# Three interleaved chains on one core: new orders of their pieces, and separate orders for the two stretches with two chains

## The chip, the core and the metric

The kernel runs on one core of a Trainium2 chip. The engines that matter are TensorE (PE, matmuls and transposes, results in PSUM), VectorE (DVE), ScalarE (ACT, functions and copies), GpSimd (POOL) and SyncE (SP, which issues the DMAs). Each engine works through its own list of instructions in order; they meet through semaphores alone. The metric is the device time of one execution in microseconds (us); a time given for a kernel is the median of its runs.

## The reference

The input is `x` of 128 sequences by 64 positions by 128 features, with a context of the same shape, two arrays of integers and a mask. Two decoder layers follow, each block added to the residual and fed by a layer norm:

```
x = x + L0_attn(layernorm(x), ...)      # Mamba-2 block (conv, scan over 64 positions, gate) and an MLP
x = x + L0_xattn(layernorm(x), ctx, pointers, ids, ...)   # window of 3 context rows per position
x = x + L0_ffn(layernorm(x), ...)       # ternary weights, 8-bit activations, gelu
x = x + L1_attn(layernorm(x), ...)      # causal attention, conv over positions, attention again
x = x + L1_xattn(layernorm(x), ctx, mask, ...)            # 16 heads over the context
x = x + L1_ffn(layernorm(x), ...)       # 8 experts, the best 2 of them weighted
```

## The kernel before

**Tiling.** The 128 sequences are cut into 16 groups of 8. A group is 512 rows, held as 4 tiles of 128 rows. All weights are loaded and prepared once, in a setup of some 50 us. `program` writes the instructions of each engine itself, with every wait on a semaphore.

**Three chains.** The work of a group is cut into three chains that run after each other. `chain_a` is layer 0: the norm of `x` (A00), the projections (A03), conv taps (A04), the scan as matmuls (A07 to A11), gate and output (A12, A13), the MLP (A14 to A16), the pointer attention (A17 to A26) and the ternary feed-forward (A27 to A32). `chain_b` is layer 1's causal attention: norm and projections (B00 to B03), a first round of attention over 4 tiles (B04 to B06), the convolution (C0, B12, B13), a second round (B14 to B16). In one tile of a round PE computes scores (B04, B14), VectorE their maxima, PE turns these (B05, L1686), ACT copies them, PE computes the shifted scores (L1693, L1703), ACT takes exp, PE weighs the values (B06, B16, L1735) and VectorE divides (`cx`, L1043 and L1045). `chain_c` is the rest: output projection (C1, L1747), norms (B20, E00), cross attention (B21 to B26), its output (C2, L1747 again), the gates (E01 to E05) and the experts X0 to X8 (up: L1840 to L1842; hid on ACT L1406 and VectorE L1184; down: L1868; weighted sum on VectorE: L1197). Chain A has its own PSUM banks (`PA`), B has `PB`, C has `PC`.

**Pieces and lists.** In the code of each engine a chain is a generator that yields the name of its next piece. `interleave` takes a string such as "BABAC..." and at each letter lets that chain put its next piece into the engine's list. Within a chain the order never changes; the string alone decides how the three are mixed, on each engine for itself. `ORDER` holds one string for each of the four engines.

**Stages.** All engines run the same stages: `chain_a(0)` alone; a stretch with A of group 1 and B of group 0; a loop of 14 trips with A of group i, B of group i-1 and C of group i-2; a stretch with B of the last group and C of the one before; the last `chain_c` alone. The two stretches with two chains ("fill" and "drain" here) use the loop's strings: letters of the missing chain are skipped. An engine that waits in one chain's piece holds back the pieces of the other chains that stand behind it.

Of the kernel before, what the change touches and what calls it, by code (L numbers as in the profile page):

```python
# [43 lines left out]
ORDER = {  # L44
    "pool": "BACBAABAAAACCAAA",
    "vector": ("BABACBCABACBAAAABCBAACABAABCACCBACABACCCBBCCCAABACBABBCBCCCBCCACACACBCBACBCABCACCABCAACBAC"
               "AAAACACACAACABCA"),
    "scalar": ("CBABAAAAABCABABCBBAACBCCBCCAABBACCCBBACCAAAABBCCBCBACBBBBABACBACBCCAACABABCCBBCAACAACABBAA"
               "CAAA"),
    "tensor": ("CBCBAABACBABACBBBACBCABCACBACBABBCBACBCBCBACBABCAACBBACBCCBBCACBBACBBBACBCCABABCCCCBCCBABA"  # L50
               "BBCCBCBCBCAAABACACBCBCCCAAABAACAAA"),
}
# [35 lines left out]
def program(nc, a, out, groups=GROUPS):  # L88
    ctx = ExitStack()
    with ctx:  # L90
# [405 lines left out]
        def _(pool):  # L496
# [118 lines left out]
        def _(v):  # L615
# [597 lines left out]
        def _(act):  # L1213
# [203 lines left out]
        def _(pe):  # L1417
# [489 lines left out]
```

## Time and profile before

| | us |
|---|---|
| median of 3 runs | 2731.47 (2727.26 to 2738.57) |
| the profiled execution | 2727.68 |
| its span, first to last instruction | 2725.6 |
| chain A alone, group 0 | 107.7 |
| fill (A of group 1, B of group 0) | 149.0 |
| 14 trips of the loop | 2170.5 |
| drain (B of group 15, C of group 14) | 144.0 |
| chain C alone, group 15 | 102.7 |

The stages are cut where VectorE starts the first instruction of each. TensorE's granted clock over the whole span is 0.859 of full speed.

How to read the profile: the page lists the busy time of each engine and the chain of work that ended last, followed back from the last instruction. "issue" is time in which an engine waited for nothing that the profile shows. The table of windows gives busy times and the granted clock of chosen stretches. The timeline lists instructions in order of time; in square brackets stands how long the engine had been idle before, and what ended that.

### The profile page before, as it was taken

Reading aid. Unit: us, or ns where it says so; the run is one execution under the profiler, and the core shown is the slowest. Engines: PE = TensorE matmul, PEld = TensorE weight load, DVE = VectorE, ACT = ScalarE, POOL = GpSimd, SP = SyncE. Lnnn points to the kernel's source line nnn. Section 1 sums busy time; section 2 is a strip of 40 time slices with the busy share of each in tenths; the row PEclk is TensorE's granted clock in tenths of the full one; section 3 lists DMA queues with packets and bytes.
Section 4 is the critical chain, followed back from the end, with each engine's and each line's share of the span. In section 5 each row is a group of like instructions: output and inputs, shape, how many; then the busy total and the mean of one; then the engine's idle time right before and its main releaser. Section 6 shows DMA issues by size and latency. Waiting matters only on the chain.

```text
span 2725.6 us, 76547 instructions
## 1 busy us (share of the span) xinstructions
PE 2254.2 (83%) x30410; PEld 1697.5 (62%) x30410; DVE 1897.1 (70%) x6077; ACT 1146.9 (42%) x2019; POOL 423.5 (16%) x706
## 2 busy tenths in 40 slices
PE   2557788888989888998988898898988889897877
PEld 1335566666657676666667676666766676666655
DVE  4364668777777867677777867777786877776454
ACT  1242443544454453445454454445444354444221
POOL 2120201112120201212120111212120111210000
PEclk9767689897998989798988979898998989798677
DMA  4000000000000000000000000000000000000000
GB/s 103 7 5 7 1 14 6 8 8 6 14 6 14 6 14 6 2 14 6 14 6 14 6 8 8 6 14 6 14 6 14 6 8 8 6 4 5 4 5 5
DMA packets 64090, 27.95 MB, mean 10 GB/s; under 512 B 32600, under 2 KB 62624, under 8 KB 63728
## 3 DMA queue, kind: packets, MB, share of 16 engines
q1 hardware_dynamic: 57120, 20.88, 3.0%
q8 instruction: 266, 4.36, 0.7%
q10 hardware_dynamic: 6608, 1.92, 0.3%
q14 instruction: 96, 0.79, 0.1%
HBM read 18.60 MB, written 4.19 MB: 8 GB/s over the span
## 4 chain that ended last, share of the span: by engine, by line
issue 38%; PE 34%; DVE 16%; POOL 6%; ACT 3%; SPq 1%; POOLq 0%; DVEq 0%; ACTq 0%; DMA 0%
PE PC L1868 7%; PE PB L1735 3%; PE PC L1840 2%; DVE acc L1197 2%; PE PC L1842 2%; PE PC L1841 2%; DVE nmx L1023 1%; PE PB L1703 1%; DVE bh L1071 1%; PE PB L1644 1%; PE PB L1693 1%; DVE amx L977 1%; PE PA L1587 1%; PE PB L1680 1%; POOL rs L519 1%
## 5 line engine op out<-in xcount | busy, mean ns | idle before, releaser
L1868 PE MATMUL PC<-mw,room_hidden 128*128 128x128 f32 x2048 | 258.3, 280 | 21.5 <-DVE acc L1197 19.4
L1868 PEld LDWEIGHTS PC<-mw,room_hidden 128*128 128x128 f32 x2048 | 245.4, 194 | 46.1 <-issue 32.9
L1023 DVE TENSOR_REDUCE nmx<-PB 128x16 f32<-128x1024 f32 x128 | 156.3, 1221 | 90.9 <-PE PB L1680 89.7
L1349 ACT ACTIVATE room_turn<-PB 128x512 f32<-128x512 f32 x256 | 139.0, 595 | 152.8 <-PE PB L1703 152.3
L519 POOL TENSOR_TENSOR rs<-var,mhalf 128x8 f32<-128x8 f32 (+1 forms) x64 | 75.5, 1180 | 689.4 <-DVE var L859 372.6
L1197 DVE SCALAR_TENSOR_TENSOR acc<-PC,cwt,acc 128x128 f32<-128x128 f32 x512 | 143.7, 343 | 55.2 <-PE PC L1868 55.1
L1735 PE MATMUL PB<-Vx,room_turn 128*64 128x18 f32 x4096 | 163.0, 225 | 10.5 <-ACT room_turn L1349 9.6
L1735 PEld LDWEIGHTS PB<-Vx,room_turn 128*64 128x64 f32 x4096 | 151.8, 156 | 31.4 <-ACT room_turn L1349 18.1
L1345 ACT ACTIVATE shift<-PB 16x256 bf16<-16x256 bf16 x128 | 48.0, 375 | 270.9 <-PE PB L1686 269.8
L1043 DVE RECIPROCAL rc<-PB 128x16 f32<-128x16 f32 x128 | 32.5, 254 | 166.1 <-PE PB L1735 166.1
L1406 ACT ACTIVATE room_hidden<-PC,mb 128x512 f32<-128x512 f32 x128 | 87.2, 681 | 87.7 <-PE PC L1842 87.7
L1680 PEld LDWEIGHTS PB<-room_keys 32*64 32x64 f16 x4096 | 69.7, 108 | 77.2 <-issue 58.2
L1671 PE MATMUL PB<-causalb,identb 128*128 128x512 bf16 x256 | 81.4, 401 | 40.2 <-ACT room_keys L1237 27.5
L1387 ACT ACTIVATE room_prob<-room_prob 128x512 f32<-128x512 f32 x128 | 78.7, 630 | 74.4 <-DVE room_prob L1105 74.4
L1693 PE MATMUL PB<-shift,pick 80*128 80x256 bf16 x512 | 92.0, 310 | 18.8 <-ACT shift L1345 18.8
L1703 PE MATMUL PB<-room_keys 32*64 32x64 f16 x4096 | 102.0, 208 | 4.7
L1703 PEld LDWEIGHTS PB<-room_keys 32*64 32x64 f16 x4096 | 72.0, 115 | 53.5 <-issue 33.8
L1096 DVE TENSOR_TENSOR room_prob<-PC,maskE 128x512 f32<-128x512 f32 x128 | 87.4, 683 | 24.3 <-PE PC L1797 24.0
L1680 PE MATMUL PB<-room_keys 32*64 32x64 f16 x4096 | 98.6, 199 | 4.6
L1808 PE MATMUL PC<-ident,room_prob 128*128 128x128 f32 x512 | 97.9, 354 | 3.9 <-DVE room_prob L1096 2.3
L1840 PE MATMUL PC<-bhh,mw1h 128*128 128x512 f16 x256 | 100.5, 392 | 0.3 <-DVE bhl L1135 0.3
L1184 DVE TENSOR_SCALAR room_hidden<-PC,mb 128x512 f32<-128x512 f32 x128 | 95.1, 743 | 8.1 <-PE PC L1842 8.1
(363 smaller groups left out, 5480.2 us busy)
## 6 DMA issues: line engine op xcount, KB each, us to landing
xin<-in_x_dram SPq DMA_DIRECT2D x16, 256.0 KB, 3.6
ctxn<-in_ctx_dram SPq DMA_DIRECT2D x16, 256.0 KB, 2.8
out_dram<-acc SPq DMA_DIRECT2D x16, 256.0 KB, 3.2
idsb<-in_itok_BxS_dram SPq DMA_DIRECT2D x32, 64.0 KB, 2.9
maskE<-in_mask_Bx1xSxS_ff_dram SPq DMA_DIRECT2D x16, 128.0 KB, 3.6
room_seg<-in_L_ffn_W_dram SPq DMA_DIRECT2D x1, 1024.0 KB, 8.2
w_in<-in_L_attn_W_in_dram SPq DMA_DIRECT2D x1, 274.0 KB, 2.8
w1m<-in_L_attn_mlp_w_dram ACTq DMA_DIRECT2D x1, 256.0 KB, 5.3
```

The source lines that it names most:

```text
L519: pool.tensor_tensor(dst, src, mhalf[:, 0:k], ALU.pow).then_inc(sig(done), 1)
L1023: v.tensor_reduce(nmx[:, t % 2, :], PB[:, :, :].rearrange("p k (a s) -> p (k a) s", s=S), AX.X, ALU.max, negate=True).then_inc(sig("shift_ ...
L1184: v.tensor_scalar(hid[:, e % 2, 1, :], PC[:, 1, :], mb1[:, 2 * e + 1:2 * e + 2], 0.0, ALU.add, ALU.max).then_inc(sig("hid_dve"), 1)
L1197: ins = v.scalar_tensor_tensor(acc[:, t, :], PC[:, 2, t * P:t * P + P], cwt[:, t, e - 1:e], acc[:, t, :], ALU.mult, ALU.add)
L1349: act.activation(PT[:, t % 2, q, :, :].rearrange("p a s -> p (a s)"), PB[:, q, :], ACT.Exp).then_inc(sig("PT_ready"), 1)
L1680: ins = mm(PB[S * b:S * b + S, j % 2, at:at + S], augT[rows_, t, 0, c_, S * b:S * b + S], augT[rows_, t, 1, c_, S * b:S * b + S], start=Fa ...
L1693: mm(PB[:, j % 2, at:at + 256], pick[:, j, :], shift[:, t % 2, :], start=(j < 2), stop=False, skip_group_check=True)
L1703: ins = mm(PB[S * h2:S * h2 + S, j % 2, at:at + S], augT[rows_, t, 1, 2 * cc + h2, S * b:S * b + S], augT[rows_, t, 0, 2 * cc + h2, S * b: ...
L1735: ins = mm(dst[S * b:S * b + S, VW * a_:VW * a_ + VW], src[:, t % 2, j % 2, 2 * (j // 2) + cc, S * b:S * b + S], vals[:, 2 * t + b, a_, :] ...
L1808: ins = tr(PC[:, q, P * a_:P * a_ + P], Pr[:, t % 2, q, 2 * a_:2 * a_ + 2, :].rearrange("p h s -> p (h s)"), ident[:, :])
L1840: mm(PC[:, c_, :], hi, bhh[:, :], start=True, stop=False)
L1868: ins = mm(PC[:, 2, tile(t)], hid[:, e % 2, c_, tile(t)], mw2[:, 2 * e + c_, :], start=(c_ == 0), stop=(c_ == 1))
```

## The change

Only strings and their use change. The four strings of the loop become four others with the same letters: on GpSimd 10 A, 3 B, 3 C; on VectorE 41, 26, 39; on ScalarE 36, 30, 28; on TensorE 36, 45, 43. Eight strings are added, four for fill (with A and B alone) and four for drain (B and C alone), with the same numbers of letters for the chains that they hold. In each engine's code the two stretches take these instead of the loop's string.

```
 ORDER = {
-    "pool": "BACBAABAAAACCAAA",
-    "vector": ("BABACBCABACBAAAABCBAACABAABCACCBACABACCCBBCCCAABACBABBCBCCCBCCACACACBCBACBCABCACCABCAACBAC"
-               "AAAACACACAACABCA"),
-    "scalar": ("CBABAAAAABCABABCBBAACBCCBCCAABBACCCBBACCAAAABBCCBCBACBBBBABACBACBCCAACABABCCBBCAACAACABBAA"
-               "CAAA"),
-    "tensor": ("CBCBAABACBABACBBBACBCABCACBACBABBCBACBCBCBACBABCAACBBACBCCBBCACBBACBBBACBCCABABCCCCBCCBABA"
-               "BBCCBCBCBCAAABACACBCBCCCAAABAACAAA"),
+    "pool": "BAACBAAABAACCAAA",
+    "vector": ("BACBAACBBBACAAABACBCAAAABABCACBCCAABACCCBCBCCAABCACABBBCCBCBCCCBACBAACCCBACBCAACABCCBAAACC"
+               "AAAAACACABAACCAC"),
+    "scalar": ("CBABAAAACBABBAACABBCACCBBACCABBACCCBBACCAAABABCCCBBCBABBABBCABACBCACBACABCACBBCACACBAAABAA"
+               "ACAA"),
+    "tensor": ("CCBABBABACAABCBBCBCAABBCCABACBABBCBACBCCBBACABCCBAABBACBCCBCBCCABBABBBCACBBCBACBCACBBCCBCB"
+               "ACABCCBCBABAACACABCBCBACAACCAAAAAC"),
+    "fill_pool": "BAAABBAAAAAAA",
+    "fill_vector": "BABAABBABAABAABAAABAABABABAABBABAABABBBBAABABAAABABAAAAAAAAAAABBAAB",
+    "fill_scalar": "BABAABAABBAABBAAABBAABBABBAAAAABBBBAABBBBBAAAABBABBAABAAAABAAAABBA",
+    "fill_tensor": ("BBABABAABABBBBABAABABABBBBABBABABAABBABABBBABBABBBAABBBBBBAABBAAABAABBBAAAAABAABAB"),
+    "drain_pool": "BCCBBC",
+    "drain_vector": "BBCCBCBBBCCBCCCBCBCCBCBCCCBBCCBCCBBCBCBCCBCCCCBCBCCCBCCBCCBCBCCCB",
+    "drain_scalar": "CBBBCBBCBCBCCCCBBCCCBBCCBBCCBCBCBCBBBCBBBCCCCBBCBCBCBCBCBB",
+    "drain_tensor": ("CCBBBCBBCCBCBBCCBCBCBCBCCBBBBCCBCBBCBCCBBCBCBCBCCBBCBBBCCCCBCBCBCBCBCBCBCBCBCBCBCBCCBBCB"),
 }
...
             alone(chain_a(0))
-            interleave(ORDER["tensor"], {"A": chain_a(1), "B": chain_b(0)})
+            interleave(ORDER["fill_tensor"], {"A": chain_a(1), "B": chain_b(0)})
             with pe.Fori(2, groups) as i:
                 interleave(ORDER["tensor"], {"A": chain_a(i), "B": chain_b(i - 1), "C": chain_c(i - 2)})
-            interleave(ORDER["tensor"], {"B": chain_b(groups - 1), "C": chain_c(groups - 2)})
+            interleave(ORDER["drain_tensor"], {"B": chain_b(groups - 1), "C": chain_c(groups - 2)})
             alone(chain_c(groups - 1))
```

The last lines stand in the same form in the code of GpSimd, VectorE and ScalarE.

## Rows read from the trace of the kernel before

**Rows 1.** The page of the kernel before: engines, and the chain by engine

```profile
PE 2254.2 (83%) x30410; PEld 1697.5 (62%) x30410; DVE 1897.1 (70%) x6077; ACT 1146.9 (42%) x2019; POOL 423.5 (16%) x706
...
issue 38%; PE 34%; DVE 16%; POOL 6%; ACT 3%; SPq 1%; POOLq 0%; DVEq 0%; ACTq 0%; DMA 0%
```

**Rows 2.** Windows by stage: stretch, length, busy us (xcount) per engine, clock, DMA, GB/s

```profile
51.70:159.40 107.70, 54.43 (x327) 35.62 (x327) 49.79 (x167) 30.10 (x46) 18.75 (x37) 0.71 0.03 7
...
159.40:308.40 149.00, 110.44 (x1307) 76.50 (x1307) 74.26 (x232) 51.73 (x89) 22.40 (x40) 0.64 0.02 6
...
463.60:616.20 152.60, 131.91 (x1900) 100.48 (x1901) 116.65 (x374) 71.36 (x126) 26.42 (x43) 0.92 0.04 9
...
616.20:774.40 158.20, 139.96 (x1901) 105.81 (x1901) 116.76 (x375) 71.57 (x126) 25.89 (x43) 0.86 0.04 9
...
308.40:2478.90 2170.50, 1897.23 (x26586) 1439.51 (x26586) 1633.32 (x5237) 1000.25 (x1765) 364.93 (x602) 0.89 0.03 8
...
2478.90:2622.90 144.00, 119.55 (x1580) 90.80 (x1580) 71.74 (x208) 41.23 (x79) 6.81 (x6) 0.74 0.02 4
...
2622.90:2725.60 102.70, 67.07 (x584) 50.27 (x584) 46.62 (x142) 21.86 (x38) 3.29 (x3) 0.68 0.02 5
```

**Rows 3.** Timeline of PE around a trip's turn: start, us, what [idle before <-releaser]

```profile
933.37 1.17 PE L1638 MATMUL PB<-ident,fh 128*128 128x128 f32 x4 [1.68 <-DVE fh L1003]
...
940.74 1.06 PE L1482 MATMUL PA<-w_in,hT 128*128 128x4 f32 x8 [0.69 <-ACT hT L1227]
...
1083.59 0.68 PE L1448 MATMUL PC<-ident,cx 128*128 128x128 f32 x2 [3.43 <-issue]
```

**Rows 4.** Timeline of PE, same trip, B13 and the keys of the second round

```profile
1019.66 0.62 PE L1465 MATMUL PB<-ident,aug 128*128 128x128 f16 x8 [0.44 <-DVE aug L725]
...
1021.29 0.60 PE L1671 MATMUL PB<-causalb,identb 128*128 128x512 bf16 x2 [1.02 <-ACT room_keys L1237]
```

**Rows 5.** Timeline of PE, same trip, from the convolution to the end

```profile
1012.03 2.89 PE L1722 MATMUL PB<-cvT,cxT 128*64 128x128 f32 x46 [0.69 <-ACT cxT L1356]
...
1034.67 1.15 PE L1855 MATMUL PC<-mb,cwT 8*128 8x128 f32 x8 [0.68 <-ACT cwT L1227]
...
1072.51 2.02 PE L1868 MATMUL PC<-mw,room_hidden 128*128 128x128 f32 x16 [0.98 <-DVE acc L1197]
...
1079.77 0.40 PE L1629 MATMUL PA<-f2T,room_chan 128*128 128x128 bf16 x4 [0.25 <-ACT room_chan L1227]
```

**Rows 6.** Timelines of ACT and then DVE, same trip, from C2 on

```profile
1017.40 0.60 ACT L1227 ACTIVATE bhT<-PC 128x512 f32<-128x512 f32 x1
...
1019.44 0.68 DVE L1130 TENSOR_TENSOR xC<-xC,PC 128x512 f32<-128x512 f32 x1
...
1020.16 0.87 DVE L714 BATCH_NORM_STATS2 bst<-xC 128x6 f32<-128x128 f32 x4
...
1048.04 0.26 DVE L1043 RECIPROCAL rc<-PB 128x16 f32<-128x16 f32 x1 [3.74 <-PE PB L1735]
```

**Rows 7.** Timeline of PE in the first two-chain stretch, 159.4 to 308.4

```profile
162.61 1.25 PE L1638 MATMUL PB<-ident,fh 128*128 128x128 f32 x4 [4.56 <-DVE fh L1003]
...
180.66 1.07 PE L1465 MATMUL PB<-ident,aug 128*128 128x128 f16 x16 [3.48 <-DVE aug L725]
...
217.22 0.38 PE L1686 MATMUL PB<-identb,shs 128*16 128x128 bf16 x2 [3.42 <-DVE shs L1031]
...
300.56 1.22 PE L1623 MATMUL PA<-identb,room_chan 128*128 128x128 bf16 x8 [2.16 <-DVE room_chan L983]
```

**Rows 8.** Timelines of PE and then DVE, second two-chain stretch, 2478.9 to 2622.9

```profile
2490.87 1.00 PE L1753 MATMUL PC<-ident,bh 128*128 128x128 f32 x4 [2.73 <-DVE bh L1071]
...
2620.52 1.12 DVE L1197 SCALAR_TENSOR_TENSOR acc<-PC,cwt,acc 128x128 f32<-128x128 f32 x4 [1.70 <-PE PC L1868]
```

**Rows 9.** Two windows of 5 us in the loop, columns as in Rows 2

```profile
665.00:670.00 5.00, 5.00 (x25) 5.00 (x25) 4.46 (x10) 1.83 (x4) 1.40 (x1) 0.50 0.01 3
...
775.00:780.00 5.00, 2.24 (x11) 2.10 (x11) 4.09 (x27) 1.09 (x2) 2.68 (x2) 0.56 0.00 0
```

More of the change, by code:

```diff
@@ L44 @@
 ORDER = {
-    "pool": "BACBAABAAAACCAAA",
-    "vector": ("BABACBCABACBAAAABCBAACABAABCACCBACABACCCBBCCCAABACBABBCBCCCBCCACACACBCBACBCABCACCABCAACBAC"
-               "AAAACACACAACABCA"),
-    "scalar": ("CBABAAAAABCABABCBBAACBCCBCCAABBACCCBBACCAAAABBCCBCBACBBBBABACBACBCCAACABABCCBBCAACAACABBAA"
-               "CAAA"),
-    "tensor": ("CBCBAABACBABACBBBACBCABCACBACBABBCBACBCBCBACBABCAACBBACBCCBBCACBBACBBBACBCCABABCCCCBCCBABA"
-               "BBCCBCBCBCAAABACACBCBCCCAAABAACAAA"),
+    "pool": "BAACBAAABAACCAAA",
[8 more added lines that the diff above has]
+    "fill_scalar": "BABAABAABBAABBAAABBAABBABBAAAAABBBBAABBBBBAAAABBABBAABAAAABAAAABBA",
+    "fill_tensor": ("BBABABAABABBBBABAABABABBBBABBABABAABBABABBABBABBBAABBBBBBAABBAAABAABBBAAAAABAABAB"),
+    "drain_pool": "BCCBBC",
+    "drain_vector": "BBCCBCBBBCCBCCCBCBCCBCBCCCBBCCBCCBBCBCBCCBCCCCBCBCCCBCCBCCBCBCCCB",
+    "drain_scalar": "CBBBCBBCBCBCCCCBBCCCBBCCBBCCBCBCBCBBBCBBBCCCCBBCBCBCBCBCBB",
+    "drain_tensor": ("CCBBBCBBCCBCBBCCBCBCBCBCCBBBBCCBCBBCBCCBBCBCBCBCCBBCBBBCCCCBCBCBCBCBCBCBCBCBCBCBCBCCBBCB"),
 }
@@ L606, in _ @@
             alone(chain_a(0))
-            interleave(ORDER["pool"], {"A": chain_a(1), "B": chain_b(0)})
+            interleave(ORDER["fill_pool"], {"A": chain_a(1), "B": chain_b(0)})
             with pool.Fori(2, groups) as i:
                 interleave(ORDER["pool"], {"A": chain_a(i), "B": chain_b(i - 1), "C": chain_c(i - 2)})
-            interleave(ORDER["pool"], {"B": chain_b(groups - 1), "C": chain_c(groups - 2)})
+            interleave(ORDER["drain_pool"], {"B": chain_b(groups - 1), "C": chain_c(groups - 2)})
             alone(chain_c(groups - 1))
@@ L1204, in _ @@
             alone(chain_a(0))
-            interleave(ORDER["vector"], {"A": chain_a(1), "B": chain_b(0)})
+            interleave(ORDER["fill_vector"], {"A": chain_a(1), "B": chain_b(0)})
             with v.Fori(2, groups) as i:
                 interleave(ORDER["vector"], {"A": chain_a(i), "B": chain_b(i - 1), "C": chain_c(i - 2)})
-            interleave(ORDER["vector"], {"B": chain_b(groups - 1), "C": chain_c(groups - 2)})
+            interleave(ORDER["drain_vector"], {"B": chain_b(groups - 1), "C": chain_c(groups - 2)})
             alone(chain_c(groups - 1))
@@ L1408, in _ @@
             alone(chain_a(0))
-            interleave(ORDER["scalar"], {"A": chain_a(1), "B": chain_b(0)})
+            interleave(ORDER["fill_scalar"], {"A": chain_a(1), "B": chain_b(0)})
             with act.Fori(2, groups) as i:
                 interleave(ORDER["scalar"], {"A": chain_a(i), "B": chain_b(i - 1), "C": chain_c(i - 2)})
-            interleave(ORDER["scalar"], {"B": chain_b(groups - 1), "C": chain_c(groups - 2)})
+            interleave(ORDER["drain_scalar"], {"B": chain_b(groups - 1), "C": chain_c(groups - 2)})
             alone(chain_c(groups - 1))
```

## Prediction, made before the changed kernel ran

> **What bounds the kernel now.** I read the page first [rows 1]: TensorE (PE) is busy for 83% of the span, VectorE (DVE) for 70%, and the chain that ended last is a third PE and four tenths "issue", in this trace mostly PE's queue working through its own order. The second view is the table of busy time by stage [rows 2], cut where VectorE passes from one stage to the next. It shows five stages: group 0's chain A alone (107.7 us), the first two-chain stretch, "fill" (149.0), fourteen trips of the loop (2170.5, or 155.0 each), the second two-chain stretch, "drain" (144.0), and the last chain C alone (102.7); 51.7 us of setup stand ahead. Four fifths of the span are the loop. In it PE is busy for 1897.2 of 2170.5 us: 273.3 us of pauses, 19.5 a trip.
>
> Then the clock column of the same rows. A trip at 0.92 takes 152.6 us, one at 0.86 takes 158.2, with the same instructions. With two levels, 1.2 and 2.4 GHz, a mean of 0.92 is 16% of 152.6 us, 24 us, at the lower one; 0.86 is 28%, 44 us. So a trip has three parts: PE work that no order changes, pauses of PE, and the extra length of the work done at 1.2 GHz. An order moves the last two alone.
>
> The third view is PE's timeline of one trip (T6, the fifth, from 930.0), for what ends each pause. The largest is the loop's own turn, 3.43 us with nothing awaited [rows 3]. The others are short, each a single hand-over to VectorE or ScalarE (ACT): 1.68 us until fh is there, 0.69 for a copy of ACT, 1.02 for the keys [rows 3, 4]. From 1012 to the trip's end I count 12 pauses over 0.15 us, together 6.6; the first, the largest and the last are in [rows 5].
>
> **The change, part by part.** No instruction is added or taken away: each list has as many A, B and C pieces as before, and each chain keeps its own order. ACT's functions come in the same sequence of kinds (exp, silu, exp, silu, exp, gelu, exp) under either list, so table loads stay as many. What changes is which ready work stands behind which wait. DMAs keep their triggers; SP's store now waits for the very last VectorE piece of a trip, before it was the last but one, and nothing on PE waits for a store. Swaps of neighbours that are both ready cost nothing: the engine does both anyway, and each covers the other's hand-over. Four places are left in a trip.
>
> *The trip's start.* C1's projection (L1747) goes ahead of B01's transposes on PE, and the add after it (L1079) ahead of fh (L1003) on VectorE. Now PE pauses 1.68 us for fh and 0.69 for hT [rows 3]. After: 0.7 for the copy of C1's transposes (ACT 0.60, by its twin for C2 [rows 6], and hand-over); then the projection; then about 1.1 until the add (0.68, by its twin L1130 [rows 6]) and the first fh are done; then some 0.6 around B02, whose values now cover the wait for hT. 2.4 against 2.4: nothing. The rest of the first half, followed in the same way up to B06 of the first attention round, is 0.4 us later: the last conv tap (A04) stands behind B03, and C23's transposes ahead of B04. One pause of 0.8 us, before the third B05, is filled by scores that stood behind it. First half: -0.4.
>
> *C2 and B13.* On PE the projection of C2 (L1747) now stands right behind its own transposes, with nothing between to cover ACT's 0.60 us copy [rows 6], which itself is queued behind a split for B12: a new pause of 1.1. On VectorE the second half of B13 (L725) moves behind C2's add and E00's statistics (0.68 + 0.87 [rows 6] and some 0.6 of L718 and L1067); PE's third B13 piece waits for it, 1.7 us where it is 0.44 now [rows 4]. C26, moved ahead, cuts the 0.69 before the convolution [rows 5] to 0.4, and the keys cost 0.7 instead of 1.02 [rows 4]. These pauses grow from 2.2 to 3.9; the second attention round starts 1.0 later.
>
> *Second attention round among the experts.* B16 and the next B14 move ahead of A21 and X0's matmuls, so that each step of the round has an expert's matmuls (2.0 us for a down step [rows 5]) to cover it. The 3.74 us that VectorE idles for L1735 [rows 6] go, and the pause of 0.68 before E05 [rows 5] with them; about 0.5 us each appear at B15 twice, and 0.4 at X0, whose hid on ACT stands behind a copy of A21.
>
> *The trip's end.* A31, B15 and X5 to X7 change places. Now PE pauses 0.48, 0.29, 0.98, 0.25 and 0.25, the last five of the twelve [rows 5]; after: 0.3 at A28, 0.5 at B15 (its shift on ACT is behind an expert's hid), 0.75 at A31, 0.35 in the last ones. X7's matmuls become the last piece on PE and their sum the last on VectorE.
>
> *Sum of a trip.* From 1012 on I followed the new lists piece by piece with the durations of T6. Laid end to end, the trip is done 1.3 us earlier; by the pauses alone, 7.2 us against 6.6 and half a microsecond of shorter ones, 0.1 later. The difference is the error of some fifty durations laid end to end. I take -0.5, between the two, and both as bounds. With the first half: -0.9 a trip; with bounds of 0.5 either way on that half, +0.2 to -2.2. Times 14: **-13** (+3 to -31).
>
> *Fill.* The first pieces are nearly those of now. B03's second lows go ahead of two conv taps, so the 3.48 us pause [rows 7] shrinks by about 2.8 for chain B. B04 goes ahead of A12 and A13, so the 3.42 [rows 7] goes, but A13 pays the same: A12's matmuls start 2.7 later. At the end A26 to A31 go ahead of the last two attention rounds: chain A gains 6 to 8 us, chain B loses 3 and then has little beside it. The later of the two ends at about 145 where it is 149: **-4**. Bounds: 0 (all given back at the end) and -9 (half of the six pauses of 2 us or more, 17.7 us; two of them, the first and the last in [rows 7]).
>
> *Drain.* PE is busy for 119.6 of 144.0 us, at 0.74 [rows 2], so few pauses are there to fill; C goes ahead of B by three or four pieces. At its end B16 comes last on VectorE, behind the 1.12 us of X8 [rows 8], and the last chain C starts with its cx: about +1.5 there, against about -2.5 where scores of C fill waits like the 2.73 [rows 8]. **-1**, from +5 (B's last rounds left with no cover, four pauses of about 1.2) to -8 (three such waits filled). The one-chain stretches are unchanged.
>
> Sum: -13 - 4 - 1 = -18. The profiled execution took 2727.7 us (span 2725.6 and 2.1 around it), 3.8 below the median shown, 2731.5. So 2709.7 for such an execution and **2713** for the median. All bounds at once give 2683 and 2740; half of the way to them, 2698 to 2726, is the forecast's own range.
>
> **The rivals.** *The clock pays back more.* Other pauses, or a trip of another length, could leave each trip with the 24 us at 1.2 GHz of today's best instead of the mean's 34 (0.89 [rows 2]). Then 14 trips take 152.6 instead of 155.0: -34, with fill and drain -39: **2692**; if these two gain clock too, some 2665. For it: trips of equal work differ by 5.6 us today. Against it: the lower level also stands in a stretch where PE is busy for 5.00 of 5 us [rows 9], so pauses alone don't explain it. The Trainium skill, "TensorE: Matmul & The Clock Gate", section "A second HAM failure mode: psum-queue depth-cycling", says that small idle gaps between groups of matmuls make the clock fall and recover again and again, and that throughput pays for it. By that rule an order with fewer gaps comes out at this rival's time; the trace agrees behind the loop's turn (0.56 [rows 9]) and not in the busy stretch at 0.50.
>
> *Nothing to measure.* PE's work is conserved and pauses only change places: trips by the pause count, -0.3 us each, -4 in all, and fill and drain give back what they gain: **2731**, from 2724 to 2738. For it: 12 short pauses, each one hand-over, and about as many under the new list.
>
> *Slower.* VectorE's queue decides: with B13 behind C2 and E00, the 1.7 us more of pauses there are not made up, and A04's 0.4 and X0's 0.4 come on top, while the 3.74 us saved lie on an engine that isn't the bound. 2.5 us a trip, +35, less 2 for the stretches: **2764**. It decides from the point where E01 on VectorE is over 1 us late, as the gates, and with them every expert's sum (L1197), then end later. For it: VectorE has few idle stretches after 1019 in which to make it up.
>
> *The separate lists don't separate.* They keep most of the old sequence, so both stretches could take what they take now: +5, inside the forecast.
>
> **How the numbers follow.** Forecast 0.44, clock 0.20, nothing 0.14, slower 0.22. About 0.5% (13.7 us) is what a measurement of this kernel can tell from no change, so "faster" is under 2717.8. Of the forecast 0.26 lie there and 0.18 above; the clock is all faster; of "nothing" 0.11 are same and 0.03 slower. Faster 0.46, same 0.29, slower 0.25. The range takes in the clock's lower end and about half of the slower case: 2665 to 2757.
>
> **What would show it.** Trips of 154.1 us on average; PE pauses of about 1.7 us before the third B13 (L1465) and 1.1 before L1747 of C2; VectorE's 3.74 gone; L1868 of X7 last on PE; fill near 145, drain near 143. It is wrong if the loop's clock leaves 0.89 by 0.02 or more, if a trip changes by over 2.2 us, or if one of the two stretches changes by over 10.

## The result, and the profile after

The changed kernel takes **2656.5 us** (median of four runs, 2648.7 to 2664.0) where the kernel before, beside it, takes 2732.9: a ratio of 0.9728, 95% interval 0.9696 to 0.9760. It is faster, as forecast, but by 76 us where 18 were forecast, and 2656.5 lies below the range of 2665 to 2757. The profiled execution is the fastest of the four: 2648.7 us, span 2646.6.

From the page: the same matmuls keep PE busy for 2209.2 us where it was 2254.2 [rows 1], 45.0 less. The second line is the granted clock in 40 slices, in tenths of full speed.

```profile
PE 2209.2 (83%) x30410; PEld 1637.9 (62%) x30410; DVE 1917.4 (72%) x6077; ACT 1141.3 (43%) x2019; POOL 412.9 (16%) x706
...
PEclk9777789898989988898998989898998889898677
```

Busy time by stage, with the columns of [rows 2]: fill, two trips, the loop, drain, the last chain C.

```profile
159.00:292.90 133.90, 99.11 (x1303) 68.90 (x1303) 73.83 (x233) 50.81 (x88) 22.50 (x40) 0.72 0.03 6
...
1202.20:1352.00 149.80, 132.47 (x1900) 99.43 (x1901) 118.18 (x375) 70.97 (x127) 25.31 (x43) 0.92 0.04 9
...
1652.60:1805.70 153.10, 135.17 (x1899) 99.69 (x1899) 118.42 (x375) 70.70 (x126) 25.31 (x43) 0.90 0.04 9
...
292.90:2408.40 2115.50, 1866.30 (x26590) 1391.09 (x26590) 1653.86 (x5237) 994.50 (x1765) 354.22 (x602) 0.91 0.03 9
2408.40:2543.60 135.20, 116.72 (x1580) 87.13 (x1580) 71.93 (x210) 42.38 (x80) 6.74 (x6) 0.76 0.02 7
2543.60:2646.60 103.00, 67.40 (x584) 50.62 (x584) 46.62 (x142) 21.85 (x38) 3.29 (x3) 0.68 0.01 3
```

Beside [rows 2]: fill 149.0 to 133.9, the loop 2170.5 to 2115.5 (151.1 a trip), drain 144.0 to 135.2. That is 15.1 + 55.0 + 8.8 = 78.9 of the 79.0 us between the spans. Each splits in two. Length less PE's busy time is pauses. A shorter busy time with the same matmuls is clock, the share of the time that TensorE runs at 2.4 rather than 1.2 GHz.

```
            pauses            PE busy (clock)
fill     38.6 ->  34.8      110.4 ->   99.1     -3.8  -11.3
loop    273.3 -> 249.2     1897.2 -> 1866.3    -24.1  -30.9
drain    24.5 ->  18.5      119.6 ->  116.7     -6.0   -2.8
sum                                            -33.9  -45.0
```

Where the pauses went, PE's timeline shows: one trip's turn and start, its middle, and two places at its end.

```profile
1196.95 2.00 PE L1876 MATMUL PC<-mw,room_hidden 128*128 128x128 f32 x16
1200.93 0.65 PE L1456 MATMUL PC<-ident,cx 128*128 128x128 f32 x4 [1.97 <-issue]
1202.27 2.08 PE L1755 MATMUL PC<-owT,bhT 128*128 128x128 f32 x8 [0.69 <-ACT bhT L1235]
1206.18 1.17 PE L1646 MATMUL PB<-ident,fh 128*128 128x128 f32 x4 [1.84 <-DVE fh L1011]
1208.22 1.25 PE L1482 MATMUL PA<-ident,h 128*128 128x128 f32 x4 [0.88 <-DVE h L759]
...
1286.09 1.16 PE L1755 MATMUL PC<-ewo,bhT 128*128 128x128 f32 x8 [0.69 <-ACT bhT L1235]
...
1290.19 0.62 PE L1473 MATMUL PB<-ident,aug 128*128 128x128 f16 x8 [1.62 <-DVE aug L733]
1291.34 0.60 PE L1679 MATMUL PB<-causalb,identb 128*128 128x512 bf16 x2 [0.53 <-ACT room_keys L1245]
...
1336.41 0.61 PE L1701 MATMUL PB<-shift,pick 80*128 80x256 bf16 x4 [0.53 <-ACT shift L1353]
...
1340.51 1.11 PE L1743 MATMUL PB<-Vx,room_turn 128*64 128x18 f32 x32 [0.79 <-ACT room_turn L1357]
```

(All lines of the code are 8 further down than before.) The turn, 3.43 in [rows 3], is 1.97 here (medians of 13 turns: 3.43 and 1.72); X7's sixteen matmuls stand last. Before the third B13 PE waits 1.62, where it was 0.44 [rows 4]. On VectorE the step that idled 3.74 [rows 6] idles 0.30. Its own turn is 2.03 (median 1.89, and 2.20 in the kernel before):

```profile
1202.15 0.87 DVE L722 BATCH_NORM_STATS2 fst<-xB 128x6 f32<-128x128 f32 x4 [2.03 <-issue]
...
1314.07 0.26 DVE L1051 RECIPROCAL rc<-PB 128x16 f32<-128x16 f32 x1 [0.30 <-PE PB L1743]
```

### The profile page after: what moved, and what is told of

Its sections match the earlier page's. It is cut to its first block, busy times and chain, and to the rows that moved or that the text cites. A ratio compares the mean times of both kernels' runs of the same rounds, so it can differ in the third digit from the quotient of the medians.

```text
span 2646.6 us, 76547 instructions
## 1 busy us (share of the span) xinstructions
PE 2209.2 (83%) x30410; PEld 1637.9 (62%) x30410; DVE 1917.4 (72%) x6077; ACT 1141.3 (43%) x2019; POOL 412.9 (16%) x706
## 4 chain that ended last, share of the span: by engine, by line
issue 62%; PE 15%; POOL 10%; DVE 8%; ACT 3%; SPq 1%; POOLq 0%; DMA 0%; DVEq 0%; ACTq 0%
POOL prod L574 2%; POOL rs L527 2%; PE PB L1652 2%; PE PC L1876 2%; POOL room_seg L560 1%; DVE bh L1079 1%; POOL dp L548 1%; POOL dp L552 1%; PE PB L1743 1%; PE PA L1482 1%; DVE h L759 1%; POOL ctxTB L600 1%; POOL acc L612 1%; POOL xb L582 1%; SPq L455 1%
## 5 line engine op out<-in xcount | busy, mean ns | idle before, releaser
L1743 PEld LDWEIGHTS PB<-Vx,room_turn 128*64 128x64 f32 x4096 | 145.4, 151 | 69.1 <-ACT room_turn L1357 42.9
L1701 PE MATMUL PB<-shift,pick 80*128 80x256 bf16 x512 | 81.4, 283 | 51.8 <-ACT shift L1353 51.8
L1688 PEld LDWEIGHTS PB<-room_keys 32*64 32x64 f16 x4096 | 70.1, 108 | 76.6 <-issue 57.6
L1235 ACT ACTIVATE room_cturn<-PC 128x512 f32<-128x512 f32 x128 | 69.8, 592 | 83.6 <-PE PC L1816 83.5
L574 POOL TENSOR_TENSOR prod<-O,sc 128x192 f32<-128x192 f32 x128 | 60.4, 509 | 282.6 <-DVE sc L935 282.6
L1849 PE MATMUL PC<-bhl,mw1h 128*128 128x512 f16 x256 | 103.1, 403 | 0.0
L1850 PE MATMUL PC<-bhh,mw1l 128*128 128x512 f16 x256 | 102.9, 402 | 0.0
L1816 PE MATMUL PC<-ident,room_prob 128*128 128x128 f32 x512 | 91.3, 328 | 10.7 <-DVE room_prob L1104 9.0
```

Of the source, the lines that this page charges most:

```text
L574: pool.tensor_tensor(prod[:, x_, t, :, :], O[:, t, :, :], sc[:, x_, t, :].unsqueeze(2).broadcast_to([P, 3, S]), ALU.mult).then_inc(sig("OW ...
L1688: ins = mm(PB[S * b:S * b + S, j % 2, at:at + S], augT[rows_, t, 0, c_, S * b:S * b + S], augT[rows_, t, 1, c_, S * b:S * b + S], start=Fa ...
L1743: ins = mm(dst[S * b:S * b + S, VW * a_:VW * a_ + VW], src[:, t % 2, j % 2, 2 * (j // 2) + cc, S * b:S * b + S], vals[:, 2 * t + b, a_, :] ...
L1849: mm(PC[:, c_, :], hi, bhl[:, :], start=False, stop=False)
L1850: mm(PC[:, c_, :], lo, bhh[:, :], start=False, stop=True).then_inc(sig("w1_ps"), 1)
```

## The experiments

Two things stood to explain: 24 us of the loop's pauses, about what the turn shrank (13 turns by 1.7), and 45 us of clock, of which no step of the prediction spoke. The theory was that the turn gave the first, and the pauses filled in a trip's first half the second. The rivals: the turn brought the clock too; or each stage's gain came from its neighbour. Strings are quoted by the letters that differ.

For the parts of a trip one table serves all runs, worked out from their traces: the mean of the first 13 trips, cut at PE's 1st, 17th, 60th and 108th piece; the last part holds the turn. A cell is length (pauses) in us; the last column is how many us of the middle stand at 1.2 GHz, from the granted clock.

```
                       trip   start 1-16   middle 17-59   60-107       end, turn    low
before                155.1   24.3 (4.7)   58.8 (5.3)   53.2 (4.5)   18.7 (5.3)   23.1
after                 151.2   24.9 (4.3)   55.4 (5.1)   54.4 (5.2)   16.5 (3.2)   13.9
X7 last only          155.4   26.0 (6.7)   58.9 (5.4)   53.6 (4.8)   16.8 (3.3)   23.1
start only            155.8   25.1 (4.3)   58.1 (5.4)   53.9 (4.5)   18.8 (5.4)   21.0
start and X7 last     154.0   26.2 (6.2)   57.3 (5.1)   53.7 (4.5)   16.9 (3.4)   19.7
first half only       152.2   24.5 (3.7)   55.8 (4.8)   53.1 (4.8)   18.7 (5.4)   16.5
second half only      154.8   25.1 (6.5)   58.8 (6.9)   54.3 (5.4)   16.6 (3.3)   18.4
middle only           151.1   23.7 (3.7)   55.6 (6.2)   53.2 (4.5)   18.6 (5.3)   11.8
middle, 17-30 only    153.7   23.5 (4.2)   58.1 (5.7)   53.5 (4.8)   18.7 (5.3)   19.4
middle, 31-59 only    153.2   24.0 (4.6)   57.4 (5.2)   53.2 (4.8)   18.7 (5.3)   20.0
after, X7 not last    155.7   24.5 (3.6)   55.6 (4.6)   56.3 (5.4)   19.2 (5.9)   16.5
after, old middle     158.7   25.7 (5.3)   59.8 (6.6)   56.7 (5.2)   16.6 (3.3)   21.5
after, hint on PE     152.2   26.7 (7.0)   55.6 (5.0)   55.4 (5.4)   14.6 (1.4)   14.7
after, hint on all    150.2   25.0 (5.2)   55.5 (5.1)   55.2 (5.2)   14.6 (1.4)   15.2
after, no loop        151.7   25.0 (5.0)   55.8 (5.0)   56.3 (5.3)   14.6 (1.4)   15.5
```

### Do the stages add up?

New lists in the loop alone; then in the two ends alone.

```diff
 loop alone: the loop's new strings, and
+    "fill_tensor": the old "tensor" without its Cs, "drain_tensor": without its As (so on each engine)
 ends alone: the old strings in the loop, the new fill_ and drain_ strings
```

> The new lists in the loop alone; the first two-chain stretch and the last run through the old lists, as before. Theory (the parts add up): of the 79 us that the two profiled spans differ by, 55 lie in the loop, 15 in fill, 9 in drain; so this kernel takes 2733 - 55 = 2678, with trips of 151.1, fill at 149 and drain at 144. Rival (the ends gain because the loop hands them another state, or the loop because of fill): the sum does not hold, with drain or fill as short as in the changed kernel, near 2657 to 2665, or a loop that gains less than 40.

> The old lists in the loop, the new ones in fill and drain alone. Theory (the parts add up): 2733 - 24 = 2709, fill near 134 with a granted clock of 0.72, drain near 135, trips of 155.0. Rival (the parts lean on each other): fill and drain together give back less than 12 or more than 36, and the trips leave 155.0 by over 1.

Loop alone: 2668.6, ratio 0.9793 (0.9752 to 0.9835). Ends alone: 2700.8, ratio 0.9906 (0.9872 to 0.9939). The product, 0.970, is the whole change's 0.973 within the intervals: the stages add up. With the loop alone, fill, loop and drain take 151.4, 2106.3 and 141.0 us, so the rival falls. Windows of the ends alone, fill, loop and drain:

```profile
161.40:295.90 134.50, 99.25 (x1302) 68.34 (x1303) 73.90 (x233) 50.82 (x88) 22.34 (x40) 0.70 0.03 6
295.90:2462.30 2166.40, 1889.39 (x26563) 1436.54 (x26591) 1632.85 (x5237) 999.41 (x1765) 363.96 (x602) 0.90 0.03 9
2462.30:2595.60 133.30, 114.72 (x1580) 86.31 (x1580) 71.56 (x208) 42.25 (x79) 6.75 (x6) 0.77 0.02 6
```

Fill and drain are as short here as in the changed kernel, and the loop is near what it was. How near two loops can be read is seen from one list in four executions: the old loop takes 2170.5, 2166.4, 2156.8 and 2179.5 us (the kernel before, the ends alone, and the two kernels under Fill), with pauses of 273 to 282 and a clock of 0.892 to 0.904. Less than some 20 us between two profiled loops shows nothing by itself.

### The turn

The branch that closes PE's loop is one record of its queue. By line, its duration in ns (min/median/max), first in the kernel before, then in the changed one:

```profile
L1873 PEldq COMPARE_BRANCH  x14: 83/3550/4009, 459.8 to 2477.3; - x14
```

```profile
L1881 PEldq COMPARE_BRANCH  x14: 83/3418/3705, 439.5 to 2405.5; - x14
```

It takes some 3.5 us in either (the 83 is the last one, which leaves the loop). What differs is what runs beside it: nothing before, X7's 2.00 us of queued matmuls after. So X7 was put last in the kernel before, and taken from last place in the changed one.

```diff
 X7 last, "tensor", the last four letters
-CAAA
+AAAC
 X7 not last: the reverse, in the new loop string
```

> The kernel before with one edit: on PE, in the loop, fill and drain, the last matmuls of the last expert (X7) go behind the three last pieces A31; in fill, where there is no chain C, nothing changes. Theory of the turn: the branch that closes PE's loop takes 3.6 us in PE's queue; with X7's 16 matmuls queued behind the last wait it runs beside them, so the pause at the turn falls from 3.5 to 1.8 and a trip by 1.7: 14 times 1.7 is 24, so 2709, at a clock of 0.89 as before. Theory of the clock: the long pause at the turn is also what lowers the granted clock in the first half of a trip, so most of the 55 us of the loop come at once: 2680 or less, clock 0.91. Rival (the turn is a fixed cost, and what is last on PE is of no weight): 2733.

> The changed kernel with one edit: on PE, in the loop alone, X7's last matmuls go back ahead of the three last pieces A31. Theory of the turn: the pause at the turn is 3.5 again instead of 1.8, 14 times 1.7 is 24: 2656 + 24 = 2680, at a clock near 0.91. Theory of the clock: the clock falls back to 0.89 too and the loop loses most of its 55 us: 2705 to 2711. Rival (the turn is a fixed cost): 2656.

X7 last: 2739.5, ratio 1.0051 (1.0024 to 1.0078). The turn did shrink, and PE's timeline shows who took it back:

```profile
1232.96 2.00 PE L1876 MATMUL PC<-mw,room_hidden 128*128 128x128 f32 x16
1236.55 0.65 PE L1456 MATMUL PC<-ident,cx 128*128 128x128 f32 x4 [1.58 <-issue]
1241.84 1.17 PE L1646 MATMUL PB<-ident,fh 128*128 128x128 f32 x4 [4.63 <-DVE fh L1011]
```

The wait for fh is 4.63 here (the median too); before, its median is 2.46, and the 1.68 in [rows 3] is the shortest in the trips from the second on. VectorE comes later, as its list is the old one: X7's sum stands ahead of the last part of chain A (xB), from which fh is made. Here, then in the kernel before:

```profile
1235.01 1.13 DVE L1205 SCALAR_TENSOR_TENSOR acc<-PC,cwt,acc 128x128 f32<-128x128 f32 x4 [2.90 <-PE PC L1876]
1236.05 1.12 DVE L1000 SCALAR_TENSOR_TENSOR xB<-PA,asc,xb 128x128 f32<-128x128 f32 x4
```

```profile
1079.11 1.13 DVE L1197 SCALAR_TENSOR_TENSOR acc<-PC,cwt,acc 128x128 f32<-128x128 f32 x4 [1.80 <-PE PC L1868]
1080.30 1.13 DVE L992 SCALAR_TENSOR_TENSOR xB<-PA,asc,xb 128x128 f32<-128x128 f32 x4
```

So xB starts 2.92 us behind PE's last A31 (median), where it is 0.14 before and in the changed kernel, whose VectorE list has X7's sum last. VectorE's own turn comes on top. The rival's time was the nearest, but its reason, a fixed turn, is wrong. X7 not last: 2710.2, ratio 0.9932 (0.9913 to 0.9951), as the theory of the clock had it, which had missed X7 last by 60 us: the loop is 2179.7 at 0.89, with 20 us more of pauses than the changed kernel and 44 more of PE's busy time. One edit, worth nothing in one order and 54 us in the other.

Next the new start (C1's projection ahead of B01), alone and with X7 last:

```diff
 start, "tensor", letters 1 to 16 (with "vector" 1 to 17, "scalar" 1 to 19, "pool" 1 to 5)
-CBCBAABACBABACBB
+CCBABBABACAABCBB
 start and X7 last: the same, and the last four letters AAAC
```

> The kernel before with the new lists for a trip's first sixteen pieces on PE alone (and the pieces that belong to them on the other engines: C1's projection and its add ahead of the second chain's fh); all else old, the turn at 3.5. Over the runs so far this part of a trip has 3.7 us of pauses where it is new and 4.7 where it is old. Theory (the start covers a wait for VectorE): one us a trip, 14 in all, less what the clock takes there: 2712 to 2722 beside 2727 of before, the stretch at the lower level near 26 us still there. Rival (this part also removes the lower clock near 26 us and behind it, and so carries the 40 us that the new first half brought): 2690 or less. Rival (nothing): 2725 to 2732.

> The same as the kernel with the new start alone, and X7 last on PE as well. Theory (the two are one edit: a shorter turn is worth something only where the new trip's first pieces on PE do not wait for VectorE, which has a turn of its own of 2.0 us): X7 alone gave nothing, the start alone about 14, both together the 2.1 to 2.5 us a trip by which turn and start together are shorter in the changed kernel, 29 to 35: 2692 to 2700. Rival (the turn is taken back here too): as the start alone, 2712 to 2722.

Start alone: 2745.0, ratio 1.0074 (1.0046 to 1.0101), slower; with X7 last 2717.3, ratio 0.9979 (0.9960 to 0.9998). The first is outside all that was expected; the second is the rival's time, not the theory's, though X7 last is worth 28 us beside the new start. In the table the new start has 0.4 us less of pauses and is 0.8 longer all the same, which is clock. With X7 last, start and turn together have 9.6 us of pauses where they had 10.0; in the changed kernel they have 7.5. So the pair alone doesn't give those 2.5 us. VectorE's end of the list has a part in them: with start and X7 last it is still the old one, and xB starts 2.92 us behind PE's last A31 again.

Then the branch itself: a hint at the loop's top that names the closing branch, on PE, later on all four engines; and a kernel with no loop.

```diff
 hint on PE (on all: the same line for pool, v and act)
-            with pe.Fori(2, groups) as i:
+            with nc.Fori(2, groups, engines=[pe.engine], hint_back_edge=True) as i:
 no loop, on all four engines
-            with pe.Fori(2, groups) as i:
+            for i in range(2, groups):
```

> The changed kernel with the fourteen trips written out one after the other on all four engines, with no loop and no branch. Theory of the turn: PE goes from X7's matmuls to the next trip's first transposes with no pause but the hand-overs: 13 times 1.6 is 21, so 2635; the clock may add some of the 44 us that it lost when the turn was made longer by 1.7, so 2610 to 2635. Rival (the turn's pause hides other waits of the next trip's first pieces, on VectorE above all, which come to light): 2650 to 2656. Rival (instructions that are fetched once each arrive too late all along): slower than 2656.

> The changed kernel with the hint for the loop's branch on all four engines, where the run before had it on PE alone. There PE's turn went (pause ahead of the trip's first transposes 1.8 to 0), and the 1.8 us came back as a wait for VectorE's first pieces, because VectorE pauses 2.0 us at its own turn. Theory: with VectorE's turn gone as well, pauses fall by 1.8 to 2.0 us a trip, 13 times that is 23 to 26: 2630, and the clock moves it by some 15 either way, as it alone makes trips of 148.2 and 155.5 out of one order with the same pauses in the kernel without a loop. Rival (VectorE's 2.0 us are not the fetch, and stay): 2650 to 2660.

The hint is an instruction of its own in PE's queue (BRANCH_PREFETCH_HINT, 14 times). With it on PE the branch takes 0.36 us:

```profile
L1881 PEldq COMPARE_BRANCH  x14: 88/360/393, 450.2 to 2424.3; - x14
```

and the turn is gone, yet the kernel takes 2652.8, ratio 0.9727 (0.9684 to 0.9769), no better. Its PE timeline at a turn:

```profile
1214.05 0.60 PE L1456 MATMUL PC<-ident,cx 128*128 128x128 f32 x4
...
1221.30 0.91 PE L1646 MATMUL PB<-ident,fh 128*128 128x128 f32 x3 [4.81 <-DVE fh L1011]
```

fh again. With the hint on all engines VectorE's 2.03 go too, and the same wait is 2.82:

```profile
1194.16 0.60 PE L1456 MATMUL PC<-ident,cx 128*128 128x128 f32 x4
...
1199.43 1.02 PE L1646 MATMUL PB<-ident,fh 128*128 128x128 f32 x4 [2.82 <-DVE fh L1011]
```

That kernel takes 2640.9, ratio 0.9694 (0.9651 to 0.9737). The loop's pauses are 249.2 in the changed kernel, 265.6 with the hint on PE and 237.9 with the hint on all. So the branch's time is the fetch of the loop's first instructions, and pauses fall only when it goes on both engines at once. The Trainium skill, "Runtime: NRT & Kernel Launch", section "Instruction fetch mechanics", says that a taken branch whose target isn't among the pages held forces a fetch before execution goes on; the trace agrees (3.42 us, 0.36 with the fetch started ahead).

With no loop: 2659.4, ratio 0.9765 (0.9732 to 0.9797), no better than with it, though its loop has 14 us less of pauses (235.0): PE is busy for 1893.6 us of its 2128.6, 27 more, at 0.90. The windows of three neighbouring trips show it:

```profile
1511.20:1658.40 147.20, 130.28 (x1898) 97.94 (x1899) 117.82 (x375) 70.98 (x126) 25.33 (x43) 0.93 0.04 9
1658.40:1813.90 155.50, 138.80 (x1898) 102.87 (x1899) 117.62 (x375) 71.30 (x127) 25.39 (x43) 0.88 0.03 9
1813.90:1962.10 148.20, 131.10 (x1898) 97.91 (x1899) 117.34 (x375) 71.02 (x127) 25.32 (x43) 0.93 0.04 9
```

One order, pauses of 16.9, 16.7 and 17.1 us, and trips of 147.2, 155.5 and 148.2: the clock alone moves a trip by 7 or 8 us, in most trips by turns.

### Which part of a trip holds the clock?

First the two halves, then the first half's middle, then that in two, then the changed kernel without it. Each edit spans all engines; PE's letters stand for it.

```diff
 first half only: "tensor" letters 1 to 59 new; second half only: 60 to 124 new
 middle only: 17 to 59 new (the next two edits together)
 17 to 30 only
-BACBCABCACBACB
+CBCAABBCCABACB
 31 to 59 only (with "pool" from its sixth letter)
-ABBCBACBCBCBACBABCAACBBACBCCB
+ABBCBACBCCBBACABCCBAABBACBCCB
 old middle: the new lists with 17 to 59 old
```

> The kernel before with the new lists from a trip's start up to the keys of its second attention round alone (on all engines; the rest of the trip, fill and drain old), so the pause at PE's turn stays at 3.5. Theory A (the granted clock of a trip's first half is set by the pauses of that half): the stretches at the lower level near 26 us and from 57 us on shrink as in the changed kernel, the clock rises to 0.90 or 0.91, and 20 to 31 of the loop's 55 us come: 2702 to 2713. Theory B (the shorter turn brings the clock): clock 0.89, trips of 155, 2728 to 2738.

> The kernel before with the new lists from the keys of the second attention round to the trip's end alone; the first half, fill and drain are old, and X7 is last on PE. Theory A (the clock is set by the first half's own pauses): the turn gives its 24 us and the clock stays at 0.89: 2705 to 2712. Theory B (the shorter turn brings the clock too): nearly the whole 55 us of the loop, 2678 to 2690, clock 0.91. Third (the turn's gain is taken back by pauses elsewhere, as it was when X7 alone was moved): 2728 to 2738.

First half: 2687.9, ratio 0.9872 (0.9840 to 0.9905), with the turn at its old length: more than theory A had, and theory B falls. Second half: 2758.3, ratio 1.0129 (1.0060 to 1.0198), outside all three; but its four runs lie far apart, at 2719.7, 2745.6, 2771.0 and 2788.5, with granted clocks from 0.873 down to 0.844, and the kernel before beside them takes 2715.5 to 2731.0. That it is slower isn't shown; that the gains of A and B aren't there is. In its profiled execution (the 2719.7) the loop's clock is 0.91, but its pauses are 307.1 where they were 273.3: by the table the pauses of the end, with the turn, are 2.0 shorter a trip, and those of the start and the middle 1.8 and 1.6 longer. So the wait for fh takes the turn back with VectorE's new end too, as long as the start is old.

> The kernel before with the new lists for the rest of a trip's first half alone, from the second chain's first scores to the keys; the start is old. Theory (the short pauses that are filled between 20 and 30 us keep the clock up there): the stretches at the lower level near 26 us go, and the trip is 1.4 shorter there and about 1 to 2 in what follows: 14 times 2 to 3.4 is 28 to 48, so 2680 to 2700. Rival (what comes ahead of that stretch decides on the clock in it, so the new start is needed too): under 12 us, 2716 to 2730.

Middle only: 2683.7, ratio 0.9867 (0.9818 to 0.9915), so theory A. Its loop:

```profile
311.30:2425.80 2114.50, 1842.78 (x26586) 1393.56 (x26586) 1635.98 (x5238) 991.96 (x1764) 358.47 (x602) 0.92 0.03 9
```

2114.5 us, as short as the changed kernel's 2115.5, with the old start, second half and turn. Pauses are 271.7 where they were 273.3; PE's busy time is 54.5 lower. (That is one execution, of 2675.3; by the ratio the gain is 36 us.) So **in the old order these 43 pieces shorten the loop by clock alone.** The place can be seen. The kernel before, in a trip of 157.9 us from 1548.2, in windows of 5 us from 25 us on:

```profile
1573.20:1578.20 5.00, 4.53 (x71) 3.81 (x58) 2.17 (x6) 2.45 (x6) 2.03 (x4) 0.61 0.02 3
1578.20:1583.20 5.00, 4.96 (x51) 3.34 (x50) 1.95 (x4) 3.87 (x6) 0.30 (x1) 0.50 0.00 0
```

and the middle alone, same place in a trip from 1212.3:

```profile
1237.30:1242.30 5.00, 4.11 (x96) 3.05 (x93) 3.67 (x11) 4.30 (x8) 0.65 (x2) 1.00 0.02 3
1242.30:1247.30 5.00, 4.96 (x101) 3.23 (x98) 1.77 (x6) 3.45 (x7) 1.67 (x3) 1.00 0.01 3
```

In the second window of either, PE is busy for 4.96 of 5 us: with 51 matmuls at 1.2 GHz, with 101 at 2.4 (not the same matmuls, as the order differs).

> The kernel before with the new lists for PE's pieces 17 to 30 of a trip alone (C's first scores ahead of B's, and two swaps that belong to them), from about 23 to 35 us. Theory A (these pieces fill 0.7 us waits in which the clock of some trips falls near 26 us, and a clock that stays up there stays up longer behind it): most of the 56 us of the whole middle, 2675 to 2692, the stretches near 26 us gone. Theory B (the pieces behind carry it): under 14 us, 2713 to 2730. The lottery (the clock answers to where each trip falls rather than to these waits): anything from 2665 to 2745, with stretches near 26 us still there in some trips.

> The kernel before with the new lists for PE's pieces 31 to 59 of a trip alone (scores of C ahead of those of B in the first attention round, A15 and C26 ahead of B's next step, and GpSimd's list from A08 on). Theory A: the stretches near 26 us stay in a third of the trips, and what is gained is under 14 us: 2713 to 2730. Theory B (these pieces carry the gain): 2675 to 2692, with the stretch from 56 us on halved while the one near 26 us stays.

17 to 30: 2708.2, ratio 0.9930 (0.9908 to 0.9952). 31 to 59: 2701.3, ratio 0.9904 (0.9871 to 0.9936). Neither theory held: both parts carry it, and 19 + 26 us are about the middle's 36 to 42. With 17 to 30 the low stretch near 26 us goes from all 13 trips; with 31 to 59 it stands in 9 of them, where it stood in 7 before, and the later ones shrink. Pauses stay (275.8 and 273.3).

> The changed kernel with the old lists for the middle of a trip's first half alone (PE's pieces 17 to 59, and GpSimd's list from A08 on). Theory (the middle carries the loop's gain): start, second half and turn together gave nothing beside the middle (loop 2115.6 with all, 2114.4 with the middle alone), so most of the 55 us are lost here: 2695 to 2712, with the stretches near 26 us or the long one from 43 us back. Rival (the gain has two sources that stand in for each other, as the clock's two kinds of trips suggest): 2660 to 2680.

Old middle: 2748.8, ratio 1.0084 (1.0049 to 1.0118), slower than the kernel before and 92 us above the changed one. Its loop and two neighbouring trips:

```profile
294.20:2511.90 2217.70, 1931.82 (x26590) 1448.94 (x26590) 1654.30 (x5237) 1001.40 (x1765) 360.76 (x602) 0.88 0.03 8
...
1406.70:1561.80 155.10, 134.21 (x1901) 101.81 (x1902) 118.09 (x375) 71.32 (x126) 25.81 (x43) 0.91 0.04 9
1561.80:1724.10 162.30, 142.07 (x1899) 105.42 (x1898) 118.36 (x375) 71.62 (x126) 25.72 (x43) 0.85 0.03 8
```

So the loop's gain needs the middle, and the other edits in the loop have no price of their own: without the new middle they cost some 50 us (1.0084 against 0.9906 with the ends alone), with it they cost nothing. The middle is not enough in every order, though: the changed kernel with X7 not last has it too and keeps its short middle (55.6), but its later pieces and its end take 56.3 and 19.2 where the changed kernel's take 54.4 and 16.5. Why the clock answers so is open. It isn't the number of pauses: of over 0.3 us there are 20.5 a trip before and 20.7 with the middle alone.

### Fill

```diff
 fill's list, new up to PE's 13th piece, then up to its 39th; the rest of it, loop and drain old
-BBAABABABABBBABABABABABBBABBBABABAABBAB... the old "tensor" without its Cs
+the first 13, or 39, letters of "fill_tensor"
```

> The kernel before with a list of its own for fill whose first thirteen pieces on PE are the new ones (up to 23 us of fill), and the old ones from there; loop and drain old. Theory A (the 3.48 us pause before B's third part of the second normalisation shrinks to 1.1, and the clock, low from 22 to 53 us now, comes back sooner): 2.4 us by the pause and some 5 to 8 by the clock, fill near 140. Theory B (the clock does not follow): fill near 146 to 147. In both the whole changes by less than a measurement tells: 2717 to 2727 beside 2727.

> The kernel before with the new pieces in fill up to the first attention round's end (39 of 81 pieces on PE, 78 us of fill), the old ones behind; loop and drain old. In the changed kernel fill was 7 us ahead at that point (C0 on PE at 72.8 where it was 80.9, with one piece of chain A ahead of it) and 14.5 at its end. Theory (the two parts add up, and the first one's 7 us are 4 of pauses and 3 of clock): fill 142 to 143. Rival (the tail's wins need the head, or the tail pays back): 138 or less, or 146 and more.

Up to 13: 2721.6, ratio 0.9980 (0.9959 to 1.0001); up to 39: 2716.3, ratio 0.9969 (0.9942 to 0.9995). For a stage of 149 us its window says more: fill takes 148.8 to 151.4 in the ten executions with the old list, 133.0 to 134.5 in the eight with the new. The first kernel's fill, and the second's:

```profile
158.80:304.70 145.90, 109.20 (x1306) 76.18 (x1307) 73.76 (x233) 51.55 (x89) 22.14 (x40) 0.65 0.02 6
```

```profile
160.40:302.60 142.20, 105.08 (x1307) 73.08 (x1307) 73.58 (x233) 51.47 (x89) 22.50 (x40) 0.69 0.02 6
```

149.0, 145.9, 142.2, 133.9: the first thirteen pieces give 3.1, of which 1.9 are pauses, so nearer to theory B; those up to 39 give 3.7, all of it clock; the tail gives 8.3, 2.3 by pauses and 6.0 by clock. Up to 39 the sum of the theory held (142 to 143), its split didn't.

### A version made of what counted

The old loop with the new middle, the new ends, and the hint on all engines:

```diff
 "tensor" letters 17 to 59 new, fill_ and drain_ strings new, hint_back_edge=True on the four loops
```

> The old loop order with the new middle of the first half alone, the new lists in fill and drain, and the hint for the loop's branch on all four engines. Theory (only the middle, the two ends and the turn matter): the middle's 56 us, the ends' 24, and 14 times some 2 to 3 us for the turns of PE and VectorE, less what a wait for VectorE takes back: 2727 - 56 - 24 - 28 = 2619, and 2610 to 2640 with the clock either way. Rival (without the new start and end of the trip, the turn's gain is taken back as it was when X7 alone was moved): 2645 to 2655, no better than 2641 of the changed kernel with the hint.

2638.7, ratio 0.9678 (0.9644 to 0.9712), inside the theory's bounds and 20 us above its point. It beats the kernel before, and its four runs (2637.3 to 2641.9) and those of the changed kernel with the hint on all (2638.4 to 2643.5) all lie below the changed kernel's lowest, 2648.7. As the intervals touch and the runs were not side by side, no more is claimed than that the new start, second half and turn aren't needed for it.

## Why the prediction was wrong

**The step that failed is the sum of a trip.** It priced pauses alone (-0.9 us a trip, -13 in all) and left PE's busy time at the mean clock of before; the clock stood beside it as a rival with a chance of 0.20. Measured: PE's busy time fell by 30.9 us in the loop, 11.3 in fill and 2.8 in drain, 45 of 79. The rival's price was near: it had 24 us of a trip at 1.2 GHz, and by that trips of 152.6 and 2692, or, without a working, 2665 with the clock of the two ends; trips came to 151.1, with some 26 us at 1.2 GHz. It named no place in the lists that would bring it. The prediction named the sign by which it would fall, a loop clock that leaves 0.89 by 0.02, and it did, at 0.91. That the rival got so little rests on one row read too far: the busy stretch at 0.50 [rows 9] shows that pauses don't explain all of the clock, not that an order won't change it. The Trainium skill, "TensorE: Matmul & The Clock Gate", section "A second HAM failure mode: psum-queue depth-cycling", was cited there for small gaps that make the clock fall and recover. The outcome is the one read from it, but the trace doesn't bear out that reading: the middle alone has as many pauses, and as many us of them, and a clock of 0.92 where it was 0.89.

**The turn was held fixed.** The prediction called it the largest pause and put X7 last on PE, and did not join the two: X7's matmuls run beside the branch, and the pause fell by 1.7 us. Over 13 turns that is 22 of the loop's -24.1. The places that were summed to -13 gave about -2 of pauses in all: by the table the start, the middle and the pieces from 60 on changed by -0.4, -0.2 and +0.7 a trip, and the end by -2.1, turn included. So that the pauses fell by more than was summed is no success of the sum. A shorter turn isn't a gain by itself either: alone it is taken back by the wait for fh.

**The trip's start,** "2.4 against 2.4: nothing": pauses of the part 4.7 to 4.3. Near in size, but not for the reason given: the prediction took 1.68 for the wait for fh from one trip, where the median is 2.46, and didn't see that the start waits for VectorE's own turn. Nothing in the sum rests on its reading of the chain's "issue" as PE's queue, which is wrong as well: the long stretches of it stand between two instructions of GpSimd (21.84 us from 646.56 on, between L552 and L519).

**C2 and B13:** 1.7 forecast before the third B13, 1.62 measured; 1.1 before C2's projection, 0.69; keys 0.7, 0.53. **The second round:** 3.74 gone (0.30 left). **The end:** 0.5 at B15, 0.53; 0.75 at A31, 0.79 before B16 beside it; X7 last. Pauses of pieces 60 to 107 grew by 0.7 a trip (4.5 to 5.2). Followed pause by pause, these places could be read ahead from the lists.

**Fill,** -4 (0 to -9): pauses fell by 3.8, its first pieces' included, and the clock gave 11.3 more; outside the bound. **Drain,** -1 (+5 to -8): -8.8, with 6.0 of pauses, so the term was too small by its own measure, and so was its bound.

**The rivals.** "Slower", 2764 by VectorE's queue at C2 and B13, didn't come; yet with the old middle the other edits give 2749, by clock (0.88; PE busy for 34.6 us more than before) rather than by pauses (12.6 more). "Nothing to measure" and "the lists don't separate" fell: the ends gave 24 us by the profile.

## What to carry to other kernels

Where the granted clock of equal trips differs, an order has two prices, its pauses and its clock, and the second can be larger and is not had by counting the first: give it a term with both ends, not a chance on the side. A gain at one engine's turn counts only when the engine it next waits for comes sooner too, by its own turn and by its own list. And test an edit inside the order in which it will stand: here one edit was worth nothing in the old order and 54 us in the new one.

## What the runs showed that was not expected

A loop's closing branch costs PE 3.4 us and VectorE a pause of 2.0, and queued matmuls run beside it; a hint takes both away. The same order, with the same pauses, runs its trips in 148.2 and 155.5 us in turns. And VectorE slowed: the loop's 5,237 instructions took it 1653.9 us where they took 1633.3, above all h (L751 before, 342 ns; L759 after, 556). By line, before and then after:

```profile
L751 DVE TENSOR_SCALAR h<-xin,mv,rs 128x128 f32<-128x128 f32 x56 | 15.6, 342 | 10.6 <-POOL rs L519 10.6
```

```profile
L759 DVE TENSOR_SCALAR h<-xin,mv,rs 128x128 f32<-128x128 f32 x56 | 27.7, 556 | 1.0
```

The 556 is a mean of two kinds: in 13 of the 14 trips one of four takes 1.27 us, and the others take 0.34. In the changed kernel all 15 long ones of the whole run start 0.07 us behind a GpSimd instruction of A03 (xb, L538) and end 0.08 us behind its end; in the kernel before, the three long ones in the whole run end 0.08 us behind a GpSimd instruction too, and no other overlaps with one. So VectorE's h seems to wait for GpSimd there; an edit that parts the two was not tried.
